# A two-layer graph network: the second backward scan of h1 replaced by a ScalarE copy

## The edit

The second scan of h1 is dropped, and with it its waits. The message layer reads h1 from the upper half of fill. A ScalarE copy from fill to pair, placed between the GELU of the group before's node layer and the copy of keep, supplies the node layer, which now waits for it.

```diff
@@ -697,6 +697,12 @@
                     act.wait_ge(keptt_ps, v - 1)
                 act.activation(kept[s][:, :, :], keep[:, ds(mirror(i, s) * TE, TE), :], ACT.Copy).then_inc(kept_ok, 1)
 
+            def pair_h1(v, s):
+                act.wait_ge(fill_ok, v + 1)
+                if known(v, 2):
+                    act.wait_ge(ce_ps, v - 1)
+                act.activation(pair[s][D:2 * D, :], fill[s][D:2 * D, :], ACT.Copy).then_inc(pairh_ok, 1)
+
             def gelu_hidden_e(v):
                 act.wait_ge(ce_ps, v + 1)
                 if known(v, 1):
@@ -728,6 +734,7 @@
                     act.activation(msg_h[:, :], psum[3][0:HM, 0:UE], ACT.Gelu, bias=bm1[:, 0:1]).then_inc(m1_ok, 1)
                     if known(v, 1):
                         gelu_out_e(v - 1)
+                    pair_h1(v, s)
                     if not (isinstance(i, int) and i == TRIPS - 1 and s == 1):
                         keep_copy(i + s, 1 - s)
                     act.wait_ge(m2_ps, v + 1)
@@ -1094,12 +1101,6 @@
                     dve.wait_ge(fin_ps, v - 1)
                 dve.tensor_tensor_scan(fill[s][:, ::-1], same[s][:, ::-1], psum[s][:, UE - 1::-1],
                                        fill[1 - s][:, 0:1], ALU.mult, ALU.add).then_inc(fill_ok, 1)
-                if known(v, 1):
-                    dve.wait_ge(pairh_ok, v)
-                if known(v, 2):
-                    dve.wait_ge(ce_ps, v - 1)
-                dve.tensor_tensor_scan(pair[s][D:2 * D, ::-1], same[s][D:2 * D, ::-1], psum[s][D:2 * D, UE - 1::-1],
-                                       pair[1 - s][D:2 * D, 0:1], ALU.mult, ALU.add).then_inc(pairh_ok, 1)
 
             def add_out(v, s):
 
@@ -1120,7 +1121,7 @@
                 dve.tensor_tensor(res[s][:, :, :], fin[:, :, 0:D], h1_row[:, :, :], ALU.add).then_inc(res_ok, 1)
 
             dve.memset(fill[1][:, 0:1], 0.0).then_inc(p2_ready, 1)
-            dve.memset(pair[1][:, 0:1], 0.0).then_inc(p2_ready, 1)
+            dve.memset(pair[1][0:D, 0:1], 0.0).then_inc(p2_ready, 1)
             dve.wait_ge(p2_ready, 3)
             stage_src(0, 0)
             stage_src(0, 1)
@@ -1306,6 +1307,7 @@
 
             def node_hidden(v, s):
                 pe.wait_ge(box_ok, v + 1)
+                pe.wait_ge(pairh_ok, v + 1)
                 if known(v, 1):
                     pe.wait_ge(ce_ok, v)
                 pe.matmul(psum[5][0:HC, 0:UE], wc1_bh[:, :], pair[s][:, :], start=True, stop=True).then_inc(ce_ps, 1)
@@ -1335,11 +1337,10 @@
                         node_hidden(v - 1, 1 - s)
                     pe.wait_ge(catt_ok, v + 1)
                     pe.wait_ge(fill_ok, v + 1)
-                    pe.wait_ge(pairh_ok, v + 1)
                     if known(v, 1):
                         pe.wait_ge(m1_ok, v)
                     pe.matmul(psum[3][0:HM, 0:UE], wm1_src[:, :], cat_t[:, :], start=True, stop=False)
-                    pe.matmul(psum[3][0:HM, 0:UE], wm1_dst[D:2 * D, :], pair[s][D:2 * D, :], start=False, stop=True)\
+                    pe.matmul(psum[3][0:HM, 0:UE], wm1_dst[D:2 * D, :], fill[s][D:2 * D, :], start=False, stop=True)\
                         .then_inc(m1_ps, 1)
                     if known(v, 1):
                         node_out(v - 1)
```

## What the kernel has to compute

```python
h = jnp.maximum(_layernorm(x, axis=-1), 0.0)
x = x + _L0_gnn_ref(h, edge_index, W, att_src, att_dst, bias)      # attention layer
h = jnp.maximum(_layernorm(x, axis=-1), 0.0)                       # h1
x = x + _L1_gnn_ref(h, edge_attr_32, edge_index_t, W_m1, ...)
...
# _L1_gnn_ref: i = source, j = destination of an edge
msg_input = jnp.concatenate([node_i, node_j, edge_vectors], axis=1)
h = _gelu(msg_input @ W_m1 + b_m1)
messages = _gelu(h @ W_m2 + b_m2)
boxes = jax.ops.segment_sum(messages, edge_indices[:, 1], num_segments=...)
pairs = jnp.concatenate([node_vectors, boxes], axis=1)
c = _gelu(pairs @ W_c1 + b_c1)
combined = _gelu(c @ W_c2 + b_c2)
return node_vectors + combined
```

## Baseline

| | |
|---|---|
| time, median of 3 runs | 1801.01 us (1800.08 to 1801.99) |
| span of the profiled execution | 1801.0 us |
| PE (TensorE) busy | 1045.3 us (58%) |
| DVE (VectorE) busy | 1047.0 us (58%) |
| ACT (ScalarE) busy | 722.5 us (40%) |
| POOL (GpSimd) busy | 1411.8 us (78%) |
| POOL busy from 1400 to 1600 us | 161.60 of 200 us, 127 instructions |
| DVE busy from 1400 to 1600 us | 85.94 of 200 us |
| ACT busy from 1400 to 1600 us | 58.89 of 200 us |
| the second scan of h1 (L1101) from 1400 to 1600 us | x16, mean 1261 ns |

### One profiled run, no edit

The page is one execution under the profiler, slowest core; times in us unless marked ns, Lnnn a source line. Parts: engine busy times, 40 slices in busy tenths (PEclk is TensorE's granted clock), DMA queues, the critical chain, the costliest instruction groups (busy, mean ns, idle before and its releaser), DMA issues. The chain is left out here.

```text
span 1801.0 us, 17379 instructions
## 1 busy us (share of the span) xinstructions
PE 1045.3 (58%) x3323; PEld 502.7 (28%) x3323; DVE 1047.0 (58%) x1692; ACT 722.5 (40%) x1130; POOL 1411.8 (78%) x1057
## 2 busy tenths in 40 slices
PE   0556666565647565665544442388866665656665
PEld 0222223232323232225443431033322222222221
DVE  4667676767767676767876674143443434444442
ACT  1445555554545454553444443133222232322221
POOL 6888888888888888823888888778888888888886
PEclk9876667676777767685555555566677777778775
DMA  2344444453535444422211112122221222221221
GB/s 69 98 117 115 114 113 127 100 139 96 141 98 132 108 123 116 119 64 64 48 39 40 42 36 40 25 46 41 47 48 41 48 41 48 42 48 42 47 46 18
DMA packets 108868, 131.73 MB, mean 73 GB/s; under 512 B 70456, under 2 KB 80671, under 8 KB 108856
## 3 DMA queue, kind: packets, MB, share of 16 engines
q1 hardware_dynamic: 60856, 99.94, 20.9%
q0 software_dynamic: 48000, 31.66, 9.6%
HBM read 67.72 MB, written 64.20 MB: 73 GB/s over the span
## 5 line engine op out<-in xcount | busy, mean ns | idle before, releaser
L477 POOL DMA_INDIRECT xe<-in_x_dram,idx_now x400 | 529.3, 1323 | 127.7 <-issue 120.1
L520 POOL DMA_INDIRECT node_table<-h1e,lidx x200 | 247.7, 1239 | 97.6 <-issue 53.3
L537 POOL DMA_INDIRECT cat<-node_table,sidx x200 | 272.3, 1362 | 65.6 <-issue 59.9
L547 POOL DMA_INDIRECT out_dram<-res,fidx x200 | 244.2, 1221 | 69.9 <-issue 51.9
L1208 PE MATMUL psum_all<-h1t,wc_bh 64*96 64x500 f32 x200 | 137.6, 775 | 215.0 <-ACT c1t L607 215.0
L1108 DVE TENSOR_TENSOR fill<-fill,g3t 64x500 f32<-64x500 f32 x50 | 33.6, 671 | 292.3 <-ACT g3t L710 292.3
L1208 PE MATMUL psum_all<-h1t,wc_h 64*96 64x500 f32 x200 | 120.7, 687 | 71.8 <-ACT h1t L599 50.8
L1304 PE MATMUL psum_all<-ident,cat 125*96 125x125 f32 x200 | 51.6, 412 | 184.2 <-DMA cat<-node_table,sidx 184.2
L584 ACT ACTIVATE n_sq<-h1n 125x1024 f32<-125x1024 f32 x50 | 52.8, 1056 | 263.5 <-DVE h1n L827 263.5
L1176 PE MATMUL psum_all<-c1t,wc 96*64 96x500 f32 x400 | 154.5, 824 | 0.0
L607 ACT ACTIVATE c1t<-psum_all,bc 96x500 f32<-96x500 f32 x200 | 125.9, 667 | 58.6 <-PE psum_all L1208 58.3
(11 more groups left out here) (151 smaller groups left out, 2391.3 us busy)
## 6 DMA issues: line engine op xcount, KB each, us to landing
xn<-in_x_dram SPq DMA_DIRECT2D x50, 480.0 KB
node_table<-h1n SPq DMA_DIRECT2D x50, 480.0 KB
out_dram<-resn SPq DMA_DIRECT2D x50, 480.0 KB
same<-same_dram SPq DMA_DIRECT2D x50, 250.0 KB, 3.3
xe<-in_x_dram,idx_now POOLq DMA_INDIRECT x400, 4.1
decay<-decay_dram SPq DMA_DIRECT2D x50, 127.0 KB
node_table<-h1e,lidx POOLq DMA_INDIRECT x200, 2.7
cat<-node_table,sidx POOLq DMA_INDIRECT x200, 3.0
```

The costliest lines, as they stand in the source:

```text
L477: pool.indirect_dma_start(out=xe[s][:, g, :], out_offset=None, in_=x, in_offset=bass.IndirectOffsetOnAxis(ap=idx_now[s][:, g:g + 1], axis= ...
L520: pool.indirect_dma_start(out=node_table, out_offset=bass.IndirectOffsetOnAxis(ap=lidx[slot][:, j:j + 1], axis=0), in_=h1e[slot][:, j, :], ...
L537: pool.indirect_dma_start(out=cat[s][:, j, 0:D], out_offset=None, in_=node_table, in_offset=bass.IndirectOffsetOnAxis(ap=sidx[s][:, j:j + ...
L547: pool.indirect_dma_start(out=out, out_offset=bass.IndirectOffsetOnAxis(ap=fidx[s][:, j:j + 1], axis=0), in_=res[s][:, j, :], in_offset=No ...
```

## Measured

Slower: a run takes 0.89% more time than it did.

The change made the kernel slower: 1813.24 us (median of 4 runs, 1811.97 to 1818.38) against 1800.62 us. The two medians are 0.70% apart; the ratio on record is 1.0089 with a 95% interval of 1.0063 to 1.0116. The profiled execution took 1811.97 us, the shortest of the four, with a span of 1810.2 us, 9.2 us more than the span before.

The account below looks back on a forecast made before the run. The prediction took GpSimd, issuing eight indirect DMAs per group of 500 edges, to bound the kernel where the change acts. Its terms, 0 + 0 - 10 us, took 1801 to 1791 us, range 1783 to 1806.

Parts of the forecast that it names:

- GpSimd bounds the phase, and gathers are lengthened inside the sum scan: Third phase: GpSimd issues eight indirect DMAs per group, 0.30 us apart; gathers begun inside VectorE's message scan lengthen, about 17 us.
- The copy delays the sum scan by about 0.5 us: ScalarE's new copy, ahead of the message GELU, starts VectorE's message scan about 0.5 us later against the gathers.
- The shifted scan would mostly miss the gathers, which would give back 10 of 17 us: After short or long landings of gathered rows, the later message scan mostly misses gather starts, saving perhaps 10 of 17 us.
- Only the sum scan and the gathers were counted: The forecast's lengthened time, about 17 us, was for gathers, with the message scan as cause; scatters and addition got no term.
- Dropping the scan gives 0 by itself: VectorE is busy less than half of this phase, so the dropped scan's 1.26 us are slack and removal gives 0.
- The strongest way to the other side: Later message scan falls on a gather start in nearly every group: 40 us instead of 17, so 1824 us; slower 0.17.

## Afterwards

### Why the prediction was wrong: the delayed scan met more of GpSimd's issues, not fewer

The main cause of the slower time (1813.24 us, against a forecast of 1791) is that more of GpSimd's issues, the instructions that start its indirect DMAs, begin while VectorE runs an instruction with two SBUF operands, the scan that sums the messages or the addition to fill, and then take up to 2.2 us instead of 1.2 to 1.3. In the profiled executions the time lost in them rose from about 20 to about 36 us. When one operand of both instructions was moved to PSUM, all 400 issues of the phase took their usual time; the changed kernel fell to 1776.2 us and the kernel before to 1780.8, so the loss was gone (four runs each don't show that the rest is a gain).

- **GpSimd bounds the phase, and gathers are lengthened inside the sum scan: right.** The 0.30 us between most of its issues stayed, and the difference of the two spans is the growth of its issues (15.6 us) less the fall of its idle time (7.0) and plus a start that was 0.5 us later.
- **The copy delays the sum scan by about 0.5 us: right in kind, short in size.** From the 15th to the 49th group the scan starts 7.70 us after cat_t (ScalarE's copy of the gathered, transposed rows) instead of 6.74 (medians). 0.77 us of this lies between the node GELU and the message GELU, where the copy stands. Besides, 9 of these groups have a distance over 9 us, with TensorE's matmuls nearly twice as long; before, none of them had.
- **The shifted scan would mostly miss the gathers, which would give back 10 of 17 us: wrong, and the step that failed.** It took two landings of the gathered rows as typical and computed two new places of the scan from them, with a delay of 0.5 us, as if everything else kept its place. Gathers that started inside the sum scan cost 17.7 us after the change against 14.0 before: 3.7 more instead of 10 less. After the change 16 of the 47 issues that start inside the sum scan start 0.2 to 0.3 us behind its start (1500.56 after 1500.34, 1511.06 after 1510.78) and so wait through most of it; before, 6 of 38. Starts inside the two instructions rose from 51 to 81 of 400.
- **Only the sum scan and the gathers were counted: too few.** The prediction put the scatters and the addition to fill at nothing, without a reason. The addition lengthens issues too (1.73 us for a gather that began in it), which cost 7.6 us against 3.6; and scatters are lengthened like gathers: inside the sum scan they cost 10.8 us against 2.7. These two are 12 of the 16 us.
- **Dropping the scan gives 0 by itself: nearly right.** With the scan dropped and no copy, so that the node layer lacks h1, the kernel took 1792.96 us against 1797.96, 0.28% less. From 1400 us on TensorE did not wait for the scan, but before that the message layer had waited 19.0 us for it in all; in the changed kernel GpSimd's longest waits at the start of the phase fell from 4.6 and 2.7 us to 3.0 and 1.1, which is some 3 us.
- **The strongest way to the other side is nearest to what happened, but for a part of it.** A scan that falls on a gather's start in nearly every group was put at 1824 us. 47 issues started inside the 50 sum scans, but only 27 of them were gathers, and the time was 1813.

That, with the scan dropped, the place of the copy decides is shown by moving it behind the message GELU, where ScalarE is about to wait: 1793.9 us, against 1814.1 for the change as it is on the same chip, with 14.8 against 35.0 us of lengthened time. But a copy ahead of the GELU isn't bad under all conditions: added to the kernel before, with its scan kept, it left the lengthened time at 21.0 us and cost 0.29%. The loss belongs to the combination, in which the scan and the issues meet more often; why the groups settle so was not shown. The slow TensorE groups go with the copy's place, 12 distances over 9 us with it ahead of the message GELU and none with it behind, but what makes TensorE slow in them stays open.

The Trainium skill, page "SBUF — State Buffer", section "Who interferes with whom", says that a VectorE instruction with two SBUF inputs contends with a GpSimd instruction that reads SBUF. The trace agrees: the issues take their row numbers from SBUF tiles, 61 of them were lengthened by the two instructions with two SBUF inputs in the changed kernel, and none with one input in PSUM. The same section infers that such a tensor_tensor doesn't hold up the making of descriptors. Here an issue that began inside the addition took 1.73 us as a whole, and no run separates its reading of the row numbers from its making of descriptors, so the inference itself is not tested.

### What to carry to other kernels

Where GpSimd's indirect DMAs set the pace, look up on the timeline what VectorE runs when a long one starts, and give the VectorE instructions that do it one operand in PSUM; here this was worth 0.9% in the kernel before (1780.8 against 1798.0 us) and about 2% in the changed one (1776.2 against 1813.2). Without that, a small delay far from the critical path can cost more than the work that was removed, as the 616 ns copy did here, and its effect could not be computed from one or two groups: count the starts over all of them, for every VectorE instruction with two SBUF operands and every kind of issue. A copy that only a later step needs is better tried first behind what the present group waits for; here that was worth 20 us (1793.9 against 1814.1).

### What the runs showed of the hardware that was not expected

A gather or scatter that starts inside a VectorE instruction with two SBUF operands mostly ends 1.0 to 1.2 us after that instruction (all 61 lengthened cases after the change), as if it got on only when VectorE had finished. Two kinds of start were free: those in the last 0.2 us of the instruction (15 of the 81 after the change), and some of those in its first 0.1 us (5 of the 81; with the copy moved, a gather from 1503.08, in a scan from 1503.05, took 1.27 us). One that began before the instruction isn't touched: with the copy moved, a gather from 1501.50 ran across the addition of 1501.97 in 1.27 us, and of 45 such overlaps after the change none took over 1.29. The scan of the same length that reads PSUM did nothing to the 48 issues that started inside it (at most 1.28 us).
